# Attention before a routed feed-forward: q and k as two fp32r parts in 52 rows a head, stacked from SBUF to SBUF

## The diff under test

q and k are cut into two fp32r parts instead of three bf16 parts. Three products of parts, two mask rows and two maximum rows make 52 rows a head, so that eight heads lie in partitions 0 to 51 and eight in partitions 64 to 115. One step takes one head; its two passes (by key for batch i, by query for batch i + 1) use the same half, and steps alternate between the halves. The parts are copied from SBUF to SBUF, as are the negated maxima, which are split before they are transposed. The four projections are plain f32 products, and a third of the number of instructions. The host hands in the context and the expert weights transposed and some weights permuted by head. The mask no longer enters as a bias of the exponential. Projections start two batches ahead instead of three, the turns are unrolled instead of looped, and some small operations move between DVE, ACT and POOL.

```diff
-PAIRS = [(0, 0), (0, 1), (1, 0), (0, 2), (2, 0), (1, 1)]
+PAIRS = [(0, 0), (0, 1), (1, 0)]
...
-        parts = sb("parts", [P, 2, 3, KC, S], BF16)
-        qs = sb("qs", [P, RING, H, S], BF16)
-        ks = sb("ks", [P, RING, H, S], BF16)
+        parts = sb("parts", [P, 2, 2, KC, S], F32R)
+        qs = sb("qs", [P, RING, HL, S], F32R)
+        ks = sb("ks", [P, RING, HL, S], F32R)
...
-                sp.dma_start(negmax_d[s, 3:6, hs].rearrange("r h t -> h r t"), nmp[:, half]).then_inc(nm_out[half], 16)
-                wait(sp, nm_out[half], 16 * (b + 1))
-                apart(sp)
-                sp.dma_start(qs[MROW:KROWS, s, hs].rearrange("r h t -> r (h t)"),
-                             negmax_d[s, :, hs].rearrange("r h t -> r (h t)")).then_inc(nm_landed[half][s], 16)
+            def negmax(half, b):
+                s = b % RING
+                sp.wait_ge(took["MTb" if half else "MTa"], b + 1)
+                for t in range(2):
+                    sp.dma_start(qs[t * HALF + NROW:t * HALF + KROWS, s, 4 * half:4 * half + 4].bitcast(F32),
+                                 nmT[8 * t:8 * t + 8, half].bitcast(F32)).then_inc(nm_landed[half][s], 16)
...
+            def stack(side, b):
+                s = b % RING
+                tile = (qs, ks)[side]
+                sp.wait_ge(part_ready[side], b + 1)
+                for n in range(len(PAIRS)):
+                    for t in range(2):
+                        sp.dma_start(tile[t * HALF + n * DEP:t * HALF + (n + 1) * DEP, s].bitcast(F32),
+                                     parts[:, side, PART[side][n], t].bitcast(F32)).then_inc(stack_landed[side][s], 16)
...
+            def split(task, b):
+                side = SIDE[task]
+                pool.wait_ge(took[task], b + 1)
+                if b:
+                    pool.wait_ge(stack_landed[side][(b - 1) % RING], 16 * 2 * len(PAIRS) * rnd(b - 1))
+                g.tensor_copy(parts[:, side, 0], qk[:, side]).then_inc(part_high[side], 1)
+                pool.wait_ge(part_high[side], b + 1)
+                g.tensor_tensor(parts[:, side, 1], qk[:, side], parts[:, side, 0].bitcast(F32), ALU.subtract
+                                ).then_inc(part_ready[side], 1)
...
                 for n in range(2):
                     for c in range(KC):
-                        for u, (lp, rp) in enumerate(PARTS):
-                            r = t_.matmul(o[:, n * S:(n + 1) * S], lhs(lp, c, n), rhs(rp, c, n),
-                                          start=(c == 0 and u == 0), stop=(c == KC - 1 and u == len(PARTS) - 1))
+                        r = t_.matmul(o[:, n * S:(n + 1) * S], lhs(c, n), rhs(c, n), start=(c == 0), stop=(c == KC - 1))
...
+                for s in range(H):
+                    t, h = s % 2, s // 2
+                    kt, qt = t * HALF, t * HALF
...
+                    for u in range(2):
+                        if has(i):
+                            r = t_.matmul(P2[s % 2][:, u * S:(u + 1) * S], ks[kt:kt + KROWS, i % RING, h, u * P:(u + 1) * P],
+                                          qs[kt:kt + KROWS, i % RING, h, :], start=True, stop=True)
+                            if u:
+                                r.then_inc(p2_ready, 1)
+                        if has(i + 1):
+                            r = t_.matmul(P1[s % 2][:, u * S:(u + 1) * S], qs[qt:qt + NROW, (i + 1) % RING, h, u * P:(u + 1) * P],
+                                          ks[qt:qt + NROW, (i + 1) % RING, h, :], start=True, stop=True)
+                            if u:
+                                r.then_inc(p1_ready, 1)
...
-                    if k == 1 and has(3, i, known):
-                        low_part("CT", i + 3, cT[:, slot_of(slot, 3)])
```

More of the change, by code:

```diff
@@ L35 @@
 RING = 3
+XRING = 6
 EPS = 1e-5
@@ L260, in g_bank, with has @@
[L260 to L266, removed]
+        y_took = sem("y_took")
+        y_ready = sem("y_ready")
+        WK, WQ, WV, WO = range(4)
+        SIDE = {"Q": 0, "K": 1}
+        PART = [[q for q, _ in PAIRS], [k for _, k in PAIRS]]
+        FIRST, LAST = -3, B + 1
+        ROUND = [len(range(s, B, RING)) for s in range(RING)]
         def bank_of(task):
             return M[BANK[task]]
-        def has(stage, i, known):
-            return True if known is None else 0 <= known + stage < B
+        def has(b):
+            return 0 <= b < B
@@ L275, in wait, with rnd, claim @@
         def wait(eng, s, value):
[L277 to L286, removed]
+            if value > 0:
+                eng.wait_ge(s, value)
+        def rnd(b, ring=RING):
+            return b // ring + 1
+        def claim(pe, task, i):
             order = [t for t in TASKS if BANK[t] == BANK[task]]
-            n = order.index(task)
-            back = 0
-            while True:
+            n, turn = order.index(task), i
+            while turn >= FIRST:
@@ L292, in claim @@
                 n -= 1
                 if n < 0:
-                    n, back = len(order) - 1, back + 1
-                if known is not None and known - back < -3:
+                    n, turn = len(order) - 1, turn - 1
+                b = turn + BATCH[order[n]]
+                if has(b):
+                    pe.wait_ge(took[order[n]], b + 1)
                     return
[L297 to L304, removed]
@@ new lines, in negmax @@
+            def negmax(half, b):
+                s = b % RING
+                sp.wait_ge(took["MTb" if half else "MTa"], b + 1)
+                for t in range(2):
+                    sp.dma_start(qs[t * HALF + NROW:t * HALF + KROWS, s, 4 * half:4 * half + 4].bitcast(F32),
+                                 nmT[8 * t:8 * t + 8, half].bitcast(F32)).then_inc(nm_landed[half][s], 16)
+            for i in range(FIRST, LAST + 1):
+                if has(i + 2):
+                    s = (i + 2) % RING
+                    wait(sp, p2_ready, H * i)
+                    for t in range(2):
+                        sp.dma_start(ks[t * HALF + MROW:t * HALF + NROW, s].bitcast(F32),
+                                     maskp_d[i + 2].rearrange("r (o t) -> r o t", o=1).to_broadcast([2, HL, S])
+                                     ).then_inc(mrow_landed[s], 16)
+                if has(i):
+                    negmax(1, i)
+                if i >= 0 and has(i + 3):
+                    s = (i + 3) % RING
+                    wait(sp, made["V"], i + 1)
+                    sp.dma_start(cT[:, s], c_v[i + 3]).then_inc(c_landed[s], 16)
+                if i >= 0 and has(i + 4):
+                    s = (i + 4) % XRING
+                    wait(sp, took["O"], i - 1)
+                    sp.dma_start(x_sb[:, s], x_v[i + 4]).then_inc(x_landed[s], 16)
+                if has(i + 2):
+                    stack(0, i + 2)
+                    stack(1, i + 2)
+                if has(i - 1):
+                    s = (i - 1) % RING
+                    sp.wait_ge(took["O"], i)
+                    sp.dma_start(out_v[i - 1], rows[:, s, :, 0:D]).then_inc(store_out[s], 16)
+                if has(i + 1):
+                    negmax(0, i + 1)
@@ new lines, in _ @@
+            far_v = slots_d.rearrange("(n p r) c -> n p (r c)", p=P, r=FARR)
+            for i in range(FIRST, LAST + 1):
+                if has(i):
+                    max_parts(1, i)
+                if i == -1:
+                    pool.wait_ge(pool_const, 9)
+                    for n in range(FARS):
+                        g.dma_start(far_v[n], far[:, :]).then_inc(far_out, 16)
+                if i == 2:
+                    pool.wait_ge(far_out, 16 * FARS)
+                if has(i - 2):
+                    finish(i - 2)
+                if has(i + 2):
+                    split("Q", i + 2)
+                    split("K", i + 2)
+                if has(i + 1):
+                    max_parts(0, i + 1)
+                if has(i):
+                    s = i % XRING
+                    pool.wait_ge(xn_ready, i + 1)
+                    pool.wait_ge(bias_ready, 3)
+                    g.tensor_tensor(x_sb[:, s], x_sb[:, s], bo_sb[:, :].rearrange("p (o n) -> p o n", o=1).to_broadcast([P, TC, D]),
+                                    ALU.add).then_inc(xb_ready, 1)
+                if has(i - 1):
+                    b = i - 1
+                    s = b % RING
+                    pool.wait_ge(ln2_chain, 4 * (b + 1))
+                    g.tensor_scalar(rs2[:, 0], mv2[:, :, 1], EPS, None, ALU.add).then_inc(rs2_chain, 1)
+                    g.tensor_scalar(rs2[:, 1], mv2[:, :, 0], -1.0, None, ALU.mult).then_inc(rs2_chain, 1)
+                    pool.wait_ge(rs2_chain, 4 * b + 2)
+                    g.tensor_tensor(rows[:, s, :, RSTD], rs2[:, 0], expo[:, :], ALU.pow).then_inc(rs2_chain, 1)
+                    pool.wait_ge(rs2_chain, 4 * b + 3)
+                    g.tensor_tensor(rows[:, s, :, NB], rs2[:, 1], rows[:, s, :, RSTD], ALU.mult).then_inc(rs2_chain, 1)
+                    g.tensor_tensor(tokf[:, :], tokf[:, :], batch_step[:, :], ALU.add).then_inc(tok_chain, 1)
```

(176 more changed lines are left out.)

997 lines of the change are left out of this document (293 added, 704 removed).

## The program it belongs to

```python
x = x + attn(layernorm(x), ctx, ctx, mask)      # x, ctx: 16 x 256 x 256, f32; 16 heads of 16
x = x + moe(layernorm(x))                       # 8 experts, one for each token, 512 slots each

q, k, v = split_heads(query @ Wq + bq), split_heads(key @ Wk + bk), split_heads(value @ Wv + bv)
logits = einsum('bhqd,bhkd->bhqk', q, k) * 0.25 + mask * -1e9
attn = softmax(logits) ; ctx = einsum('bhqk,bhkd->bhqd', attn, v) ; return ctx @ Wo + bo

probs = softmax(x @ wg); idx = argmax(probs)    # token -> expert
locations = cumsum(one_hot(idx)) - one_hot(idx) # slot in the expert, dropped at 512
out = gate * (x[slot] @ W[expert].T + b[expert])
```

## Baseline

| | |
|---|---|
| time, median of 3 runs (lowest to highest) | 577.01 us (576.66 to 578.31) |
| span of the profiled execution | 572.6 us |
| PE busy | 448.5 us (78%) |
| DVE busy | 373.9 us (65%) |
| ACT busy | 318.0 us (56%) |
| POOL busy | 276.3 us (48%) |
| chain that ended last | DMA 33%, PE 22%, issue 11%, DVE 10% |
| of it, negmax_d<-nmp | 17% |
| DMA | 77.76 MB in 114768 packets, 111429 of them under 2 KB |

### Its profile

The page is one execution under the profiler, slowest core; times in us unless marked ns, Lnnn a source line. Parts: engine busy times, 40 slices in busy tenths (PEclk is TensorE's granted clock), DMA queues, the critical chain, the costliest instruction groups (busy, mean ns, idle before and its releaser), DMA issues.

```text
span 572.6 us, 12564 instructions
## 1 busy us (share of the span) xinstructions
PE 448.5 (78%) x3684; PEld 321.6 (56%) x3684; DVE 373.9 (65%) x1003; ACT 318.0 (56%) x589; POOL 276.3 (48%) x389
## 2 busy tenths in 40 slices
PE   3535588989896989797979889898989598628960
PEld 2424355766574767475756666666766364527850
DVE  5204555878684888687868677776878384427961
ACT  2431466758483768396757666676666366512210
POOL 3541433646463556454646454656453234312774
PEclk9975979989796999799989897999899799967995
DMA  8589788879697969595969898989888603317321
GB/s 270 188 255 126 111 132 145 108 177 103 167 97 170 101 165 110 161 111 156 109 177 90 187 97 174 101 172 119 151 120 130 97 28 119 133 40 249 125 99 64
DMA packets 114768, 77.76 MB, mean 136 GB/s; under 512 B 12131, under 2 KB 111429, under 8 KB 114562
## 3 DMA queue, kind: packets, MB, share of 16 engines
q1 hardware_dynamic: 109426, 64.79, 67.3%
q0 software_dynamic: 4224, 12.08, 5.8%
q10 hardware_dynamic: 1088, 0.53, 0.3%
HBM read 47.56 MB, written 29.98 MB: 135 GB/s over the span
## 4 chain that ended last, share of the span: by engine, by line
DMA 33%; PE 22%; issue 11%; DVE 10%; POOL 9%; ACT 6%; SPq 6%; POOLq 1%; DVEq 0%; ACTq 0%
DMA negmax_d<-nmp 17%; PE bank L964 7%; DMA c_sb<-in_ctx 6%; PE bank L955 5%; PE bank L1010 3%; PE bank L1021 3%; PE bank L979 3%; POOL nmp L470 2%; ACT probs L639 2%; DMA split_d<-parts 2%; DVE g_y L935 2%; DMA qs<-in_L_ffn_W 2%; POOL nmp L473 2%; DMA out<-ks,g_tok 2%; DMA qs<-negmax_d 2%
## 5 line engine op out<-in xcount | busy, mean ns | idle before, releaser
L776 DVE TENSOR_REDUCE mx<-bank 128x2 f32<-128x512 f32 x256 | 169.2, 685 | 96.0 <-PE bank L1021 93.6
L639 ACT ACTIVATE probs<-bank,mbias 128x512 f32<-128x512 f32 x256 | 166.2, 690 | 73.0 <-PE bank L1010 72.3
L1010 PE MATMUL bank<-qs,ks 102*128 102x256 bf16 x512 | 104.9, 289 | 42.7 <-DMA qs<-negmax_d 41.0
L1021 PE MATMUL bank<-ks,qs 99*128 99x256 bf16 x512 | 105.2, 291 | 13.9 <-DMA qs<-split_d 12.1
L979 PE MATMUL bank<-probs,v_sb 128*32 128x256 f32 x1024 | 87.6, 416 | 0.5 <-ACT probs L639 0.3
L1010 PEld LDWEIGHTS bank<-qs,ks 102*128 102x128 bf16 x512 | 44.0, 102 | 74.5 <-DMA qs<-negmax_d 32.3
L1021 PEld LDWEIGHTS bank<-ks,qs 99*128 99x128 bf16 x512 | 48.8, 103 | 35.6 <-issue 17.6
L596 ACT ACTIVATE qk<-bank,bias_qk 128x256 f32<-128x256 f32 x64 | 27.0, 473 | 46.1 <-PE bank L964 46.1
L555 POOL DMA_INDIRECT slots_d<-rows,sloti x32 | 33.3, 1040 | 31.3 <-DVE sloti L828 24.5
L486 POOL TENSOR_TENSOR qk<-qk,parts 128x512 f32<-128x512 f32 x32 | 37.1, 1159 | 15.3 <-ACT parts L605 15.3
L492 POOL TENSOR_TENSOR parts<-qk,parts 128x512 bf16<-128x512 f32 x32 | 37.1, 1160 | 15.2 <-ACT parts L610 15.2
(11 more groups left out here) (113 smaller groups left out, 785.1 us busy)
## 6 DMA issues: line engine op xcount, KB each, us to landing
split_d<-parts SPq DMA_DIRECT2D x32, 384.0 KB, 4.5
ks<-split_d SPq DMA_DIRECT2D x96, 128.0 KB
qs<-split_d SPq DMA_DIRECT2D x96, 128.0 KB
slots_d<-weT POOLq DMA_DIRECT2D x8, 520.0 KB, 6.8
g_rows<-slots_d SPq DMA_DIRECT2D x8, 520.0 KB, 5.3
x_sb<-in_x SPq DMA_DIRECT2D x16, 256.0 KB, 2.9
c_sb<-in_ctx SPq DMA_DIRECT2D x16, 256.0 KB, 3.1
xr<-in_x SPq DMA_DIRECT2D x16, 256.0 KB, 3.9
```

What stands on the lines that cost most here:

```text
L639: a.activation(probs[:, n % 4], P2[n % 2][:, :], ACT.Exp, bias=mbias[:, slot, (n // 2) % 2:(n // 2) % 2 + 1], scale=SCALE).then_inc(exp_do ...
L776: v.tensor_reduce(mx[:, h], P1[h % 2][:, :].rearrange("p (q t) -> p q t", q=TC), AX.X, ALU.max).then_inc(max_done, 1)
L1010: r = t_.matmul(P2[n % 2][:, j * S:(j + 1) * S], ks[0:KROWS, slot, h, c * P:(c + 1) * P], qs[0:KROWS, slot, h, :], start=True, stop=True)
L1021: r = t_.matmul(P1[h % 2][:, q * S:(q + 1) * S], qs[0:XROW, s, h, q * P:(q + 1) * P], ks[0:XROW, s, h, :], start=True, stop=True)
```

## Forecast, written ahead of the run

Prediction took PE (TensorE) to lead inside a turn, with some 2 us more work against 2.1 us of idle time removed. Lead-in, turns and tail summed as 47 + 16 x 25.7 + 80 = 538 us, between 495 and 584.

## Measured

The kernel now needs 17.3% more time.

The change made the kernel slower: 680.83 us, median of four runs (675.06 to 714.69), against 577.66 us for the kernel before (four runs, 576.66 to 580.33); the ratio is 1.173, with a 95% interval of 1.165 to 1.180. Runs of the changed kernel and of some experiments spread by 2% and more with TensorE's granted clock; the ratios use the quicker ones, and the profiles shown are of one run each.

The account below looks back on a forecast made before the run.

Parts of the forecast that it names:

- a lead-in of 47: Stretch before the first exponential: to end at 47 us, 23 earlier than the 70.2 us of the kernel before.
- sixteen turns of 25.7: Stretch from first to last exponential, sixteen turns: each to take 25.7 us, 0.5 less, 8 us in all.
- a tail of 80: Stretch after the last exponential: weights' transposes go, one small turn is added, 80 us instead of 82.
- 64 logit matmuls: PE's fp32r logit matmuls in a turn: to take 8.0 us instead of 7.4 for the bf16 logits.
- f32 products: The projections' sixteen f32 products in a turn, 0.49 us each: to take 7.9 us instead of 6.0.
- The idle 2.1 us: PE's wait at the turn's start for maxima coming back through DRAM: direct copy should remove its 2.1 us.
- The other side: Slower case: one-head steps in lockstep, no overlap of two passes in one half; turn 29 us, 591 us; slower 0.19.

## Afterwards

### Why the prediction was wrong

I forecast 538 us (495 to 584): a lead-in of 47, sixteen turns of 25.7, a tail of 80. Measured were 680.83. Of the 140 us by which the profiled span of 677.9 passes this sum, the turns hold 113, the lead-in 20 and the tail 7.

**The main cause.** The changed kernel takes 103 us more than the kernel before (680.8 against 577.7) because in each of its sixteen turns TensorE works 13.8 of 32.8 us at half clock, against 4.2 of 26.2 before; that is 4.8 of the 6.6 us by which a turn grew, 77 us in all. The other 1.8 us are longer work and waits. Both come above all from the two passes of a step lying in the same half of the rows: with the by-query pass moved to the other half, and nothing else, the turn as if at full clock fell from 25.9 to 23.7 us, half clock to 8.4 us a turn, and the kernel took 600 us.

**How the clock is held down.** In the changed kernel TensorE waits 1.73 us at each turn's end for the routing's one-hot rows, and in 14 of the sixteen turns the clock falls to half at that place, between 1.1 us before the wait's end and 1.9 us after it. In the turn shown it then stayed at half for 20 us while TensorE was recorded busy without a gap; in other turns for 7 to 24 us. With products whose result is overwritten put into the wait, which shortened it to 0.84 us, half clock fell to 6.6 us a turn (638 us); with the passes in different halves, to 8.4 (600 us); with both, to 2.6 (569 us). In the kernel before, taking the logits from 102 rows to 52 and nothing else raised it from 4.2 to 8.5 us a turn in the run profiled, and let the clock fall twice after 10 us in which TensorE was recorded busy. So in the changed kernel the falls follow a wait, and they last up to 24 us with the passes in one half and up to 10 with them in two; that few rows by themselves lengthen the half clock is shown in the kernel before only. A run with the by-key pass over 116 rows, its logits sums of two heads', took 639 us with 6.1 us of half clock a turn, but its wait was down to 0.90 us, so it does not tell the rows from the wait. The Trainium skill, "TensorE: Matmul & The Clock Gate", in "Part 1: The HAM clock gate", has a monitor that releases the clock when it finds the array busy and lets it fall when the array was idle. The falls after waits agree with it in kind. The 20 us at half clock with TensorE recorded busy throughout, and the falls after 10 us recorded busy, do not follow from it, and here the measurement decides.

**Point by point.**

- *The turn was to fall from 26.2 to 25.7 us; it rose to 32.8.* This is the step that failed. I summed matmul durations read at full clock and left the granted clock as it was. No term of the sum held the 4.8 us a turn that the longer half clock cost.
- *64 logit matmuls were to take 8.0 us at 0.125 each.* Inside a step they follow at 0.12 us, as predicted, but a step has 0.2 us more at its edges, 0.67 in all, where two bf16 pairs took 0.45; this term was too small. Neighbouring steps lie in different halves, and where nothing stands between two of them the trace has both within 0.68 us, which is a part of why the turn as if at full clock grew by 1.8 us and not by 3.5 for the logits alone.
- *f32 products were to cost 0.49 us each, 2 us a turn.* Right in size: eight halves take 1.93 us from start to the next task. In the kernel before, f32 products alone changed nothing (ratio 1.002), and the changed kernel with the wait filled and the passes in different halves still has them and takes 569 us, so they are not the cause.
- *The idle 2.1 us were to go.* The wait for the maxima went, and DMA fell from 33% to 4% of the chain of waits. A wait of 1.73 us for the one-hot rows, which the sum did not have, took its place.
- *The lead-in was to end at 47 us; it ended at 66.6.* I left out the issue of 24 copies a batch. SyncE's timeline and the chain of waits of the changed kernel show it:

```profile
21.58 3.88 SPq L269 DMA_DIRECT2D qs<-parts  x6
25.50 8.33 SPq L269 DMA_DIRECT2D ks<-parts  x6
```
```profile
32.37 8.88 DMA ks<-parts
```

  Twelve copies take 12.3 us to issue, and the last lands 8.9 us later, at 41 us; the second batch's twelve stand ahead of the maxima's copy again, which lands 7 us after its issue. The lead-in so ended 20 us after the forecast, though 3.6 us earlier than before; what each of these steps is worth was not tried.
- *The tail was to take 80 us; it took 86.7, against 82.5 before.* TensorE's granted clock was 0.72 in it and 0.81 before, with about the same busy time (48.1 and 47.4 us). Where its 7 us come from was not tried.
- *The other side, a turn of 29 us without overlap of the two passes in one half.* That was the right mechanism at under half of its size: 3.3 us a turn over the forecast, where 7.1 were measured. I gave slower a chance of 0.19, and had no price for what it does to the clock.

The Trainium skill, "TensorEngine Tiling (Array Packing)", in "Key Properties", says that different tiles of the array work in parallel, and that changing the tiling mode drains the engine. The traces agree with both: with the by-query pass moved to the other half, the two passes of a step start at the same 303.53 us, and a step of the changed kernel pays about 0.1 us more at each edge than between its matmuls.

**What stays open.** In the changed kernel the length of a stretch at half clock goes with the place of the fall. In the four turns where the clock fell during the wait, it stayed at half for 24 us; where it fell 1.1 to 1.9 us after it, for 7 to 10 us, once for 20. Why was not tried, nor were the one-hot rows earlier in the turn, which would take the wait away instead of shortening it.

### What to carry to other kernels

When a change packs matmuls into half of the array's rows, put matmuls that are issued together into different halves; side by side, a step took 0.43 instead of 0.67 us here, and half clock fell from 13.8 to 8.4 us a turn. Sum a stretch as if at full clock and price the clock by itself, from the granted clock of its rows: busy share alone hid 13.8 us a turn. When a wait is taken off a path, look for the next one on the same engine, since with the clock it can cost more than its own length (work put into one of 1.73 us, which left 0.84, gave back 2.8 us a turn; put into one of 1.55, which left 0.66, with the passes side by side, 1.9).

### What the hardware showed that was not expected

- TensorE was recorded busy for 20 us on end at half clock. The kernel before, with its logits in 102 rows, was back at full clock within 3.4 to 10.2 us; with 52 rows and nothing else changed, half clock took 8.5 instead of 4.2 us of a turn in the run profiled, and the clock fell twice after 10 us in which TensorE was recorded busy throughout.
- Four f32 matmuls take 1.93 us from start to the next task, twelve fp32r ones 1.51; put into the kernel before, they left its time where it was, with less half clock (3.2 against 4.2 us a turn).
- An SBUF-to-SBUF copy of 128 KB takes 0.6 us of SyncE to issue, up to 1.7 while, in the lead-in, the initial fill of the slots runs.
